# Both engine loops of a two-stage convolution kernel written out as straight-line code

**Profiler page.** How to read it: one execution, slowest core, us unless ns; L and a number is a source line. 1 busy time by engine, 2 the same in 40 slices (tenths; PEclk the granted TensorE clock), 3 DMA queues, 4 the chain that set the end, 5 groups by cost and what they waited for, 6 DMA issues and landing times.

```text
span 1867.8 us, 34097 instructions
## 1 busy us (share of the span) xinstructions
PE 1666.6 (89%) x13256; PEld 1150.0 (62%) x13256; DVE 1633.8 (87%) x2384; ACT 874.0 (47%) x943; POOL 413.1 (22%) x239
## 2 busy tenths in 40 slices
PE   3789779779997599999999999999999999999997
PEld 2789779779996455555555555555555555555554
DVE  5778558567888999999999999999999999999994
ACT  1556446456664444444444444444444444444432
POOL 2323223232331011212121212212121212121121
PEclk9999889899998899999999999999999999999999
DMA  8999797797985433454435453544445443545332
GB/s 178 252 224 279 195 260 204 203 272 194 269 219 180 175 135 144 169 197 161 168 145 208 151 190 139 186 179 175 154 159 206 150 179 139 202 163 187 142 140 102
DMA packets 126105, 344.34 MB, mean 184 GB/s; under 512 B 26819, under 2 KB 93123, under 8 KB 121667
## 3 DMA queue, kind: packets, MB, share of 16 engines
q1 hardware_dynamic: 126018, 343.04, 58.0%
HBM read 239.97 MB, written 103.04 MB: 184 GB/s over the span
## 4 chain that ended last, share of the span: by engine, by line
PE 39%; DVE 22%; issue 5%; DVEq 0%; ACT 0%
PE pair L1003 22%; PE bank L1003 17%; DVE high L1133 4%; DVE mid L1121 3%; DVE high L1124 2%; DVE high L1149 1%; DVE mid L1148 1%; DVE high L1125 1%; DVE high L1180 1%; DVE high L1160 1%; DVE mid L1122 1%; DVE mid L1117 1%; DVE high L1126 1%; DVE high L1162 1%; DVE high L1161 1%
## 5 line engine op out<-in xcount | busy, mean ns | idle before, releaser
L1003 PE MATMUL bank<-high,low 128*128 128x392 f16 x3456 | 593.4, 331 | 39.1 <-DVE high L1133 37.6
L1003 PE MATMUL pair<-high,low 128*128 128x392 f16 x3456 | 591.2, 331 | 24.3 <-issue 23.5
L1003 PEld LDWEIGHTS bank<-high,low 128*128 128x128 f16 x3456 | 335.4, 97 | 289.2 <-issue 47.4
L1003 PEld LDWEIGHTS pair<-high,low 128*128 128x128 f16 x3456 | 334.9, 97 | 272.9 <-issue 30.5
L967 POOL TENSOR_TENSOR high<-high 128x1568 f32<-128x1568 f32 x63 | 243.1, 3859 | 980.2 <-ACT high L1050 980.2
L438 PE MATMUL bank<-high 120*128 120x168 f16 (+3 forms) x4608 | 314.4, 223 | 50.4 <-issue 44.5
L438 PEld LDWEIGHTS bank<-high 120*128 120x128 f16 (+1 forms) x4608 | 308.9, 100 | 55.0 <-issue 46.3
L620 DVE TENSOR_TENSOR high<-pair,high 120x1024 f16<-120x1024 f32 x192 | 234.1, 1220 | 93.9 <-ACT high L512 93.1
L1029 ACT CAST high<-high 128x1218 f16<-128x1218 f32 x128 | 154.5, 1207 | 303.1 <-DVE high L1126 263.0
L512 ACT CAST high<-pair 120x1024 f16<-120x1024 f32 x192 | 194.1, 1011 | 206.4 <-PE pair L416 206.4
L416 PE MATMUL pair<-perm,mid 128*120 128x128 f32 (+1 forms) x1536 | 217.1, 287 | 18.0 <-DVE high L620 12.8
(11 more groups left out here) (105 smaller groups left out, 1123.8 us busy)
## 6 DMA issues: line engine op xcount, KB each, us to landing
low<-in_x SPq DMA_DIRECT2D x32, 1568.0 KB, 18.4
depthwise_out<-high SPq DMA_DIRECT2D x32, 1568.0 KB, 12.0
high<-depthwise_out SPq DMA_DIRECT2D x64, 784.0 KB, 7.0
high<-in_x SPq DMA_DIRECT2D x64, 784.0 KB, 8.2
out<-high SPq DMA_DIRECT2D x63, 784.0 KB, 3.7
high<-band_vectors SPq DMA_DIRECT2D x32, 900.0 KB, 8.8
low<-in_x SPq DMA_DIRECT2D x16, 1624.0 KB, 7.0
mid<-in_x SPq DMA_DIRECT2D x16, 1624.0 KB, 7.4
```

Of the source, the lines that this page charges most:

```text
L1003: last = nc.tensor.matmul(acc, wt[:, ci, k, dx, zw, c * P:(c + 1) * P], U[h][:, zx, ci, k, :, dx:dx + W], start=(n == 0), stop=(n == 9 * C ...
```

**Starting point.**

- time, median of 3: 1871.29 us (1869.8 to 1879.73)
- time of the profiled execution: 1869.57 us
- its span: 1867.8 us
- instructions executed: 34097
- PE busy: 1666.6 us (89%)
- PE weight load busy: 1150.0 us (62%)
- DVE busy: 1633.8 us (87%)
- ACT busy: 874.0 us (47%)
- POOL busy: 413.1 us (22%)
- chain that ended last: PE 39%, DVE 22%, issue 5%
- instruction queues: q8: 72 packets, 1.18 MB; q14: 15 packets, 0.11 MB

**Computes.**

```python
xn = (x - mean(group)) / sqrt(var(group) + 1e-5)          # 32 groups of 8 channels
rep = silu(bn(conv(xn, w3, pad=1), g1, b1, m1, v1) + bn(conv(xn, w1, pad=0), g2, b2, m2, v2))
y = rep + conv(xn, dw7, pad=3, groups=256) + conv(xn, dwk, pad=3, groups=256)
out = x + silu(bn(y, g3, b3, m3, v3))
```

**Patch.** Both loops are replaced by Python loops, so that every chunk and every image is emitted as instructions of its own, on all five engines. The arguments of the steps are then Python integers: wait values and DRAM offsets become constants, and the branches, the register arithmetic and the loops' ends are gone. The order of the work on each engine, the buffers and the semaphores stay as they were.

```diff
@@ -232,12 +232,7 @@
         def run(eng, step):
 
-            for n in range(4):
-                step(n, n // 2, n % 2, 0, n)
-            with eng.Fori(1, CHUNKS // 4 - 2) as r:
-                for q in range(4):
-                    step(r * 4 + q, r * 2 + q // 2, q % 2, r, q)
-            for n in range(CHUNKS - 8, CHUNKS):
+            for n in range(CHUNKS):
                 step(n, n // 2, n % 2, n // 4, n % 4)
 
@@ -887,10 +882,8 @@
         def images(eng, image):
 
-            image(0, True)
-            with eng.Fori(1, B - 1) as b:
-                image(b, True)
-            image(B - 1, False)
+            for b in range(B):
+                image(b, b < B - 1)
```

**Effect.** The edit saved 3.4% of the run time.

| | before | after |
|---|---|---|
| time, median of 4 | 1873.18 us (1869.8 to 1879.73) | 1810.31 us (1809.02 to 1812.38) |
| ratio, 95% interval | | 0.966 (0.963 to 0.969) |
| profiled execution | 1869.57 us | 1812.38 us |
| its span | 1867.8 us | 1810.6 us |
| instructions executed | 34097 | 31643 |

The kernel is 3.4% faster, 63 us by the medians and 57 us by the two profiled spans.

The account below looks back on a forecast made before the run. PE was taken to set the depthwise stage's pace. From 1871.3 us, less 56 for four jumps, plus 4 for DMA, less 1.5 in the dense stage, came about 1818 us, range 1808 to 1836.

Parts of the forecast that it names:

- A jump costs 14 us, four of them 56 us: Depthwise stage, PE's loop ends: 11 us standing and about 3 us slower work per jump back; writing out saves 56 us.
- DMA, now without pauses, takes 4 us back: Depthwise stage: DMA loses its catch-up pauses, a chunk needing 14 to 16 us against PE's 14.9; +4 us over 20 chunks.
- PE's 1.47 us at each image end are hidden behind DVE's split, 1 to 2 us in all: Dense stage, 14 image ends: DVE's split hides the jump, leaving 0.1 us an image, -1 to -2 us in all.
- the longer code starves PE through full DMA engines, 1885 us: Straight depthwise chunks: code fetch starves PE over 3 us in each of 20, near 1885 us; chance of slower 0.04.

**Why the prediction was right, and where its terms were off.**

**The main cause.** PE's depthwise loop had a body of four chunks, 1568 matmuls and weight loads. At each jump back its code had to be fetched again, and PE stood for two stops, 6.2 us and, nine matmuls later, 4.8 us. Its granted clock fell to 0.50 and stayed there for nearly 4 us behind the second stop. Four jumps cost 57 to 58 us. Three measurements carry this: with PE's depthwise loop alone written out the kernel took 1810.9 us, as much as with everything written out (1810.3); with PE's body halved to two chunks, and nine jumps in place of four, it took 1812.5 us, with 9 large code packets in a 360 us stretch in place of 42, and none in 240 us of its rounds where the kernel before has 29; with PE's dense body doubled from 864 to 1728 matmuls and weight loads, and half of the jumps, it took 1895.3 us where the kernel before took 1875.9, with 60 code packets in 1000 us in place of 7.

The fetches stand in the stops. In the kernel before, PE's first stop is from 186.06 to 192.24 us and its second from 193.47 to 198.31 us. The DMA view has two packets of PE's code in 186 to 188 us, and one in 194 to 196 us:

```profile
q8 instruction: 2, 0.03, 12.9%
```
```profile
q8 instruction: 1, 0.02, 3.5%
```

**"A jump costs 14 us, four of them 56 us": right.** The prediction took the price from the band loads, 28.8 us apart across a jump and 14.9 otherwise. The four intervals across a jump are 28.8, 29.4, 29.9 and 30.2 us, 118.3 us in all; as ordinary chunks of 15 us they would be 60. That is 58 us. The first jump alone, which was the one read, is the cheapest of the four.

Most of the 3 us beyond the standing itself goes with PE's clock. Busy time by window of the kernel before (PE, PEld, DVE, ACT, POOL, granted clock, DMA share, GB/s) around the first jump:

```profile
180.00:186.00 6.00, 5.31 (x73) 4.99 (x71) 4.78 (x9) 3.95 (x6) 0.00 (x0) 1.00 1.05 322
186.00:192.00 6.00, 0.06 (x3) 0.00 (x0) 2.29 (x7) 0.68 (x2) 4.01 (x5) 0.69 0.97 247
192.00:198.00 6.00, 1.23 (x9) 0.90 (x9) 0.00 (x0) 0.00 (x0) 1.11 (x1) 0.50 1.06 345
198.00:204.00 6.00, 5.69 (x53) 5.62 (x54) 1.76 (x2) 1.91 (x3) 0.00 (x0) 0.67 0.81 187
204.00:208.00 4.00, 4.00 (x57) 3.98 (x55) 3.19 (x4) 3.12 (x5) 0.00 (x0) 1.00 0.08 14
```

While PE stands, the granted clock falls from 1.00 to 0.50, that is from the level of 2.4 to that of 1.2 GHz. PE does 53 matmuls in the 6 us after the second stop, where 73 went into 6 us before the jump, and its clock is at 1.00 again from 202 us on (0.51 in 201 to 202 us, 1.00 in 202 to 203). The 35 matmuls from 198.31 us on take 4.2 us, and their like take 2.4 us at full clock. With some 0.6 us in the nine between the stops that is 2.4 of the 2.9 us. The rest wasn't traced.

**"DMA, now without pauses, takes 4 us back": this step missed.** It counted on 14 to 16 us a chunk for DMA against PE's 14.9. DMA carried a chunk's 4.1 MB at 275 to 283 GB/s (in windows from 190 to 430 us, share 1.00 to 1.01), and no wait of PE for data came with it. Chunks come every 15.07 us with all written out. With PE's loop alone written out DMA is as full (0.99 of the time) and they come every 15.00 us, so the 0.07 us, 1.4 us over 20 chunks in place of the 4, is hardly DMA's price. A share near 1.00 tells that the engines always had something to do, not that they were behind. What makes the 0.07 us wasn't tried; the chunks that the kernel before had written out show it too (500.02, 515.09 and 530.17 us).

**"PE's 1.47 us at each image end are hidden behind DVE's split, 1 to 2 us in all": the cause is right, the row was misread.** The row that was read, at 986.29 us, is the start of an image's second half, where no loop ends. That PE started 0.1 us behind the split there says nothing of a jump, and that the amount came out near is luck. At the image starts, 948.34 and 1024.37 us, PE stood 1.61 us in the kernel before, with DVE's split as the releaser. With the dense loop alone written out the kernel took 0.9992 of its time before (0.9978 to 1.0006). PE still stood 1.50 us there, at the start and in the middle of every image, and an image gained 0.09 us. So the stop isn't the jump: PE waits there for DVE's split. With both loops written out the dense stage from its first matmul on was 1.4 us shorter, and the stretch ahead of it 1.6 us longer, so nothing of it reached the total. The trace of before already showed the stop without a jump: image 15 was outside the loop, and PE stood 1.47 us at its start and 1.50 us in its middle.

```profile
1784.64 6.21 PE L1003 MATMUL bank<-high,low 128*128 128x392 f16 x36 [1.47 <-issue]
1822.60 6.21 PE L1003 MATMUL pair<-high,low 128*128 128x392 f16 x36 [1.50 <-issue]
```

These are two starts of halves in the kernel before, the ones of image 15. "issue" as the releaser means that the profile shows no wait, and here it is put beside what is a wait for DVE.

**The rival, "the longer code starves PE through full DMA engines, 1885 us": didn't happen.** It would have taken some 3.5 us of standing in each of 20 chunks. In the stretch of 130 to 490 us the written-out kernel fetches 47 packets of code, as many as the looped one did, since the looped one fetched its body again every round. The load of the DMA engines does bear on a fetch that PE has to wait for: with less than half of the data in the looped rounds the eight stops summed to 28.8 us in place of 44.5.

**The sum.** 1818 us was forecast and 1810.3 us measured, inside the range of 1808 to 1836. The forecast took 53.5 us off, and the two profiled executions differ by 57.2 us. The jumps gave 58 us in place of 56, the slower chunks took about 1.5 us in place of 4, the one interval behind the end of the depthwise loop gave 1 us (16.06 us in place of 15.07), and the dense stage gave nothing in place of 1.5 us. The other 4 us lie in where the figures stand: the sum started from 1871.3 us, 1.7 us above the profiled execution of before, and the profiled execution of after is 2.1 us above its median. The runs of the kernel before lie between 1869.8 and 1880.7 us, those of after between 1809.0 and 1812.4 us. In another trace with the depthwise loop in place, that of the dense loop alone written out, the eight stops sum to 49.2 us and not 44.5, with one of 9.4 us. That the wider spread of before comes from the stops is therefore likely, but only argued.

The Trainium skill (Runtime: NRT & Kernel Launch, Instruction fetch mechanics) says that a taken branch whose target isn't in the current 2-page window forces a DMA fetch before execution can continue, and that kernels therefore prefer full unrolling. The same section of the Trainium skill gives pages of 16 KiB, 256 instructions, and an instruction memory of 128 KiB, 2048 instructions, for PE. The pages agree with the traces, 16 KB a packet, and so does the fetch before PE goes on. The window of two pages, 512 instructions, doesn't: loops of PE of about 784 and of 864 matmuls and weight loads ran without being fetched anew. Nor does a body have to be over 2048: one of 1568 was fetched anew. Of these runs, the length at which a jump of PE begins to cost lies between 864 and 1568.

**What to carry to other kernels.**

Where an engine stands for some microseconds at a loop's end with "issue" as the releaser, compare the packets of the instruction queues inside and outside the loop: a body that is fetched anew every round costs a stop at every jump, and on PE the clock on top, and shortening the body cures it as well as writing it out. Price a jump by the interval of a regular event across it (a load that every chunk has), which holds the standing and the slow clock together, and read all of the jumps. Before a stop is put down to the jump, look for the same stop where there is none: in the prologue, in the last iteration, in the other half of the body. And count from the stage's first row which rows are the ones at the jump.

**What the hardware showed that was not expected.**

- A doubled body can make a loop slower though it halves the jumps: +18 us for 6 jumps of 1728 matmuls and weight loads in place of 13 of 864.
- The looped kernel fetches about nine packets of code a round of four chunks (42 in 4.8 rounds), where four chunks written out take about six (37 in 24 chunks). That the two to three packets more a round are read past the loop's end for nothing is an inference from the counts.
- PE's stop at a jump comes in two parts in the depthwise stage, 6.2 us, nine matmuls, 4.8 us, and in one of about 3.6 us in the dense stage, where 36 matmuls take 7.9 us and leave the next packet more time. The load of DMA isn't the difference: its share is 0.46 over the dense stage but 1.00 to 1.03 in each of the six stops. What makes it wasn't tried.
